# Moving two stack writes of the second batch from the scalar engine's DMA queue to the sync engine's

## The edit

The two DMAs that write part 1 of batch 1 (one into q_stack, one into k_stack) leave the scalar engine's program, where they stood between the writes of part 0 and the exponential of lambda. The sync engine now issues them, behind the first shift DMA and ahead of the writes of part 2. The wait for the data, on qk_mid, goes with them.

```diff
                     shift_rows(s, half)
                     if s == 0 and half == 0:
+                        sp.wait_ge(qk_mid, 2 * NCH)
+                        write_parts(sp, 1, 1)
                         sp.wait_ge(qk_lo_pool, 6)
                         write_parts(sp, 1, 2)
                         load_max(1, 1)
...
             act.wait_ge(qk_hi, 2 * NCH)
             write_parts(act, 1, 0)
-            act.wait_ge(qk_mid, 2 * NCH)
-            write_parts(act, 1, 1)
             act.wait_ge(lam_in, 1)
```

## The computation

```python
def attn_a(x, w_qkv, w_proj, b_proj, ..., sub_norm_w):      # DIM 128, H 16, HD 4
    q, k, v = jnp.split(x @ w_qkv.T, 3, axis=-1)            # q, k: (B, N, H, 2, HD), v: (B, N, H, 2*HD)
    def sdpa(qi, ki):
        s = jnp.einsum('bnhd,bmhd->bhnm', qi, ki) * scale
        return jnp.einsum('bhnm,bmhe->bhne', jax.nn.softmax(s, axis=-1), v)
    o = sdpa(q[:, :, :, 0], k[:, :, :, 0]) - lam * sdpa(q[:, :, :, 1], k[:, :, :, 1])
    o = rms_norm(o, sub_norm_w) * (1.0 - LAMBDA_INIT)
    return o.transpose(0, 2, 1, 3).reshape(B, N, C) @ w_proj.T + b_proj

x = x + attn_a(layernorm(x), ...)
x = x + ffn(layernorm(x), ...)        # 64 experts, top 8
x = x + attn_b(layernorm(x), ...)
x = x + ffn(layernorm(x), ...)
```

## The kernel as it stood

| | |
|---|---|
| median of 3 runs | 1070.0 us (1066.9 to 1070.48) |
| the profiled execution, its own time | 1067.94 us |
| its span in the trace | 1066.1 us |
| PE busy | 1003.9 us (94%) |
| DVE busy | 961.3 us (90%) |
| ACT busy | 885.9 us (83%) |
| POOL busy | 489.0 us (46%) |
| DMA moved | 108.51 MB, mean 102 GB/s |
| chain that ended last | DVE 54%, PE 27%, ACT 7%, DMA 5% |

### One profiled run, no edit

The page is one execution under the profiler, slowest core; times in us unless marked ns, Lnnn a source line. Parts: engine busy times, 40 slices in busy tenths (PEclk is TensorE's granted clock), DMA queues, the critical chain, the costliest instruction groups (busy, mean ns, idle before and its releaser), DMA issues.

```text
span 1066.1 us, 21613 instructions
## 1 busy us (share of the span) xinstructions
PE 1003.9 (94%) x8026; PEld 519.3 (49%) x8026; DVE 961.3 (90%) x1183; ACT 885.9 (83%) x1467; POOL 489.0 (46%) x913
## 2 busy tenths in 40 slices
PE   7699999999999999999999999999999999999998
PEld 4122332333333333323323336777777778787876
DVE  7999999999999999999999956989977988798665
ACT  5289999999999999999999986868776777687765
POOL 6504756465556646463545556343313231323331
PEclk9589999999999999999999999999999999999999
DMA  7820221022012101110110007575767575768773
GB/s 226 291 82 2 62 61 41 23 62 61 18 46 62 51 2 52 52 38 16 52 51 22 2 2 174 152 187 144 187 163 187 133 181 163 198 152 195 193 191 90
DMA packets 80312, 108.51 MB, mean 102 GB/s; under 512 B 23824, under 2 KB 33424, under 8 KB 80208
## 3 DMA queue, kind: packets, MB, share of 16 engines
q1 hardware_dynamic: 71568, 99.09, 35.0%
q10 hardware_dynamic: 8640, 8.05, 2.5%
HBM read 94.65 MB, written 11.53 MB: 100 GB/s over the span
## 4 chain that ended last, share of the span: by engine, by line
DVE 54%; PE 27%; ACT 7%; DMA 5%; issue 5%; SPq 1%; POOL 0%; DVEq 0%; ACTq 0%
DVE NEGMAX L1171 47%; PE PS L1606 6%; PE PS L1608 6%; PE PS L1607 6%; DMA GATE<-gate_d 4%; PE PS L1508 3%; DVE HF L1210 2%; DVE HL L1218 2%; ACT HH L1045 2%; PE PS L1481 2%; ACT PR L953 2%; ACT PS L1052 1%; PE PS L1339 1%; ACT L1052 1%; SPq L522 1%
## 5 line engine op out<-in xcount | busy, mean ns | idle before, releaser
L1171 DVE TENSOR_REDUCE NEGMAX<-PS 128x1 f32<-128x1024 f32 x512 | 584.6, 1209 | 4.7 <-PE PS L1442 4.3
L953 ACT ACTIVATE PR<-PS 128x512 f32<-128x512 f32 x1024 | 538.5, 601 | 40.5 <-PE PS L1481 31.3
L1508 PE MATMUL PS<-PR,VG 128*32 128x256 f32 (+1 forms) x3840 | 321.9, 407 | 12.5 <-ACT PR L953 1.4
L1481 PE MATMUL PS<-QB,KB 32*128 32x512 bf16 x1024 | 261.1, 388 | 4.1 <-DMA QB<-SHT 2.8
L1442 PE MATMUL PS<-KA,QA 32*128 32x512 bf16 x992 | 195.0, 390 | 18.0 <-DVE NEGMAX L1171 14.7
L1210 DVE TENSOR_TENSOR HF<-PS,GATE 128x1024 f32<-128x1024 f32 x128 | 156.2, 1221 | 57.3 <-ACT PS L1052 46.0
L1481 PEld LDWEIGHTS PS<-QB,KB 32*128 32x128 bf16 x1024 | 78.4, 91 | 233.3 <-ACT PR L953 123.3
L1052 ACT ACTIVATE PS<-PS 128x1024 f32<-128x1024 f32 x128 | 129.2, 1010 | 71.5 <-PE PS L1608 71.0
L1045 ACT ACTIVATE HH<-HF 128x1024 fp32r<-128x1024 f32 (+1 forms) x136 | 139.8, 1029 | 29.1 <-DVE HF L1210 26.8
L1218 DVE TENSOR_TENSOR HL<-HF,HH 128x1024 fp32r<-128x1024 f32 (+1 forms) x111 | 139.7, 1259 | 9.4 <-ACT HH L1045 9.3
L1508 PEld LDWEIGHTS PS<-PR,VG 128*32 128x32 f32 x3840 | 76.5, 108 | 125.3 <-issue 64.4
(11 more groups left out here) (195 smaller groups left out, 995.1 us busy)
## 6 DMA issues: line engine op xcount, KB each, us to landing
GATE<-gate_d SPq DMA_DIRECT2D x256, 256.0 KB, 4.1
QA<-q_stack SPq DMA_DIRECT2D x64, 128.0 KB, 2.6
KA<-k_stack SPq DMA_DIRECT2D x64, 64.0 KB, 2.4
QB<-q_stack SPq DMA_DIRECT2D x15, 256.0 KB, 3.2
KB<-k_stack SPq DMA_DIRECT2D x15, 256.0 KB, 3.2
RAWU<-in_L_ffn_W_up_dram SPq DMA_DIRECT2D x16, 128.0 KB, 2.6
X<-in_L_attn_a_x_dram SPq DMA_DIRECT2D x4, 256.0 KB, 4.0
gate_d<-CWT SPq DMA_DIRECT2D x8, 128.0 KB, 2.3
```

The costliest lines, as they stand in the source:

```text
L953: nc.scalar.activation(PR[:, s % PRING, r, :], PS[:, SCORE_BANK[n], :], ACT.Exp, scale=SCALE_A).then_inc(p_ready, 1)
L1171: nc.vector.tensor_reduce(NEGMAX[:, hs % 2, col:col + 1], PS[:, e:e + 2, :].rearrange("p b n -> p (b n)"), axis=AX_X, op=ALU.max, negate=T ...
L1481: mm(PS[:, SCORE_BANK[n], :], KB[strip, u, mt * P:(mt + 1) * P], QB[strip, u, half * BANK:(half + 1) * BANK], start=True, stop=True).then_ ...
L1508: last = mm(PS[STRIP * r:STRIP * (r + 1), 7, cols], VG[:, u, mt, r // 2, :], PR[:, s % PRING, r, cols], start=mt == 0, stop=mt == TB - 1 a ...
```

## Measured

New time over old: 0.9978, so close to no change.

After the change the median is 1065.93 us (1063.56 to 1070.95, 20 runs), beside 1068.05 us for the kernel before (1066.71 to 1070.96, 20 runs). The ratio is 0.9978, with a 95% interval of 0.9968 to 0.9987: some 2.4 us of 1068. The span of the profiled execution went from 1066.1 to 1063.5 us.

A forecast was written before the change was run, and what follows sets the result against it. The prediction took VectorE's row maxima (584.6 us busy, 4.7 us idle ahead of them) to set the pace. The closed 1.99 us gap and smaller gaps behind it were taken as 2.6 us in sum: 1070.0 to 1067.4 us, range 1064.8 to 1070.3.

The forecast's parts named there:

- VectorE's 512 reductions to row maxima set the pace: Through the attention: VectorE is busy 584.6 us with 4.7 us idle ahead of its reductions; delays to them carry to the end.
- the shift would land 2.6 us sooner: First shift, 16 KB: with 1.05 MB of writes at some 400 GB/s issued behind it, it lands near 49 us.
- the DMA engines were full: At the first shift: its 5.7 us was put down to DMA traffic of 398, 406 and 385 GB/s from 42.25 to 52 us.
- the gap of 1.99 us would close: VectorE at the first scores: still busy with its last maxima until 50.35 us, so its 1.99 us of idle time goes.
- the smaller gaps of VectorE right behind it: Behind the first scores, where TensorE is late: the gaps shrink by some of the rest of the 2.6 us.
- The gain of 2.6 us that was forecast: Whole kernel: 2.6 us taken as the sum, 1070.0 to 1067.4 us, with all later work moved by that much.
- The way to a slower kernel: Third step of exponentials: last part, issued near 50.5 us, landing past 58.03 makes it wait; at 59.5 costs 1.5 us, 1071.5 us.

## Afterwards

### Why the prediction was right, and where it was off

The main cause of the gain: the first shift, the DMA of 16 KB that the first scores of the second pass wait for, is no longer asked for behind 1.05 MB of stack writes. It lands 3.0 us after its issue, not 5.7, and VectorE's idle time of 1.99 us at that place is gone. With the writes ahead of the shift again, but issued by the sync engine, the landing was 5.7 us, the gap 1.98 us and the ratio 0.9995 (0.9985 to 1.0005); with the writes back on the scalar engine, but issued 0.14 and 0.54 us behind the shift, the gap was 0 and the ratio 0.9989 (0.9979 to 0.9999). So it is the order in which the bytes are asked for, not the engine that issues them.

- That VectorE's 512 reductions to row maxima set the pace, so that a gap there is carried to the end, held: their idle time fell by 2.6 us, the maxima ended 2.63 us sooner, counted from the first of them, and the span is 2.6 us shorter.
- That the shift would land 2.6 us sooner, from 1.05 MB at some 400 GB/s, held: 2.7 us. With one of the two writes moved it was 1.1 us. The reason given beside it, that the shift was slow because the DMA engines were full, is too short: after the change they are as full (402 GB/s from 45.5 to 48.75 us, was 406), and the shift lands in 3.0 us. What counted was how much had been asked for ahead of it.
- That the gap of 1.99 us would close held. That the smaller gaps of VectorE right behind it would shrink by some of the rest came out in size, from 1.73 to 1.22 us, but perhaps in part by luck, as one thing had not been thought of. In that stretch TensorE works at a granted 1.2 GHz, half of its 2.4, and how many gaps VectorE sees depends on when the full clock comes. After the change it came at 58.0 us, 3 us sooner than before, about as much as the scores did (9.2 us behind the first scores, before 9.4). Had it come near 61 us as before, some of the gain would probably have been lost; that is argued, not shown. With the writes issued ahead of the shift by the sync engine it came 7.0 us behind the first scores, and there the later gaps were 0.68 us smaller than before with no help from the order. So the 0.5 us that the smaller gaps add to the gain isn't shown to come from the earlier landing.
- The gain of 2.6 us that was forecast is the difference of the two profiled spans; the medians of 20 runs differ by 2.1 us, and the ratio stands for 2.4 us (1.4 to 3.4). The predicted 1067.4 us was 1.5 us above the measured 1065.93: it started from 1070.0 us, the median of three runs, where 20 give 1068.05, which is 1.95 us too high, and a gain 0.5 us larger than that of the medians made up for some of it.
- The way to a slower kernel, the scalar engine's third step of exponentials waiting for the last of the stack writes of batch 1, was rightly seen and wrongly sized. The last write was forecast to be issued near 50.5 us and to land near 55, from two more issues of 1.3 us. The two issues took 0.59 us each, though the DMA engines moved as much as before (399 to 406 GB/s from 46 to 48 us); what was smaller, by the 1.05 MB, was the amount asked for ahead of them. The last write went out at 48.48 us and landed 4.1 us later, at 52.6, when the step could start only at 55.66 us. So the margin was 3 us, not next to nothing. With 1.5 MB more behind the shift the wait came true: the last write landed at 58.9 us, the scalar engine stood still for 2.76 us, VectorE was idle for 1.1 us more than after the change, and the ratio was 0.9997 (0.9986 to 1.0008).

### What to carry to other kernels

A small DMA that an engine on the critical path waits for is to be issued ahead of bulk writes that nobody needs yet; in this kernel it gained the bottleneck engine's own idle time at that wait, 2.0 us, and some 0.5 us of smaller gaps behind it, and a landing another 1.2 us sooner gained nothing at that place. Look for the first wait of the bottleneck engine, see how long the DMA took from issue to landing, and what was asked for just before it, on any queue. What is moved back must still have its bytes landed by the next wait: here 1.5 MB more moved back made a new wait of 2.76 us, and the gain could no longer be seen.

### What the runs showed of the hardware

A queue of its own didn't protect the small DMA. In the kernel before, the shift was issued on the sync engine's queue (q1), while the bulk stood on the scalar engine's (q10); its landing took 5.7 us, and 5.7 us too with the bulk on its own queue. The DMA queues of the kernel before (packets, MB, share of 16 engines), first from 46 to 50 us, then from 48 to 50 us; q1 had the shift, issued at 45.85 us, and two more writes, issued at 46.49 and 47.85 us:

```profile
q10 hardware_dynamic: 786, 1.54, 99.6%
q1 hardware_dynamic: 80, 0.07, 4.8%
```

```profile
q10 hardware_dynamic: 414, 0.80, 103.7%
q14 instruction: 1, 0.01, 1.0%
```

So from 48 to 50 us no packet of q1 moved at all, though the shift had been issued more than 2 us before.

The Trainium skill, "DMA: Bandwidth & Descriptors", section "Issuing engines are not separate DMA queues", says that DMAs issued by the scalar, the sync or the GpSimd engine run on the same 16 DMA engines and interleave; the first half agrees with the 5.7 us on either queue. The same page, section "Queues, rings and completion order", says that each DMA engine takes turns between the queues that have work, a packet at a time. By that rule q1 should have had a share of the engines, and the shift should have passed the bulk, as soon as its descriptors were there; the 4.8% and the 5.7 us fit it only if they came late. Two queues did share the engines elsewhere: with the scalar engine issuing the two writes right behind the shift, q10 had 61.1% and q1 43.0% from 50.5 to 52 us. Whether the shift waited in the DMA engines or before them, no run here tells. The issues don't settle it: the same write of part 1 into k_stack took 1.43 us to issue in the kernel before and 0.59 us after the change, but the shift itself took 0.59 us in both.

The full clock of TensorE came at different distances from the first scores, with the same instructions on TensorE: 9.4 us in the kernel before, 9.2 after the change, 7.0 with the two writes issued ahead of the shift by the sync engine, 8.9 with the scalar engine issuing them with the shift, and 7.4 with one of the two behind it (worked out from the mean granted clock of windows of 1 us, for one step from half to full). With 1.5 MB more behind the shift it was 12.6 us, with the scalar engine's wait of 2.76 us in between. What the traces have in common is the stretch at 1.2 GHz itself. Worked out in the same way, it ran from 30.2 to 61.0 us in the kernel before, 30.7 us long, and was as long with 1.5 MB more behind the shift (32.7 to 63.4 us); in the other four it was 27.3 us long, after the change from 30.7 to 58.0 us and with the writes ahead of the shift from 31.3 to 58.6 us. So the distances differ with the moment at which the clock fell too, long before the shift. Why a stretch was the one or the other isn't shown. Over all runs the mean granted clock is 0.9862 after the change, 0.9852 in the 35 runs of the kernel before and 0.9853 in the 12 with the writes ahead of the shift, whose profiled execution had 0.986; so the shorter stretch in that profile isn't likely to be the rule there.
